# Two of five aggregations with the high and low halves of the right operand in one 512-column matmul

## The diff under test

For L2 and L3B the low and the high part of the right operand lie side by side in one tile (`r0`), and one 512-column matmul multiplies both with the high part of the left block; a second one, 256 columns, adds low times high to the upper half of the bank. The eviction adds the halves: a first pass scales the lower half and adds the term into `u[:, 2]`, a second pass scales the upper half and adds that. The other aggregations and `weigh` take the low part at 256 columns where it was 258.

```diff
--- before.py
+++ after.py
@@ -146,8 +146,9 @@
 
         x_in = sb("x_in", [P, NB, D])
         x = sb("x", [P, NB, D])
-        r_hi = [sb(f"r{k}_hi", [P, NB, RW], F32R) for k in range(2)]
-        r_lo = [sb(f"r{k}_lo", [P, NB, RW], F32R) for k in range(2)]
+        r0 = sb("r0", [P, NB, D + RW], F32R)
+        r_hi = [r0[:, :, D:D + RW], sb("r1_hi", [P, NB, RW], F32R)]
+        r_lo = [r0[:, :, 0:D], sb("r1_lo", [P, NB, D], F32R)]
         adj_in = sb("adj_in", [P, 2, 2, CH])
 
         wm = [sb(f"wm_{s}", [P, FB, D], F32R) for s in ("hi", "lo")]
@@ -159,7 +160,7 @@
         bv_row = sb("bv_row", [P, D])
         bk_row = sb("bk_row", [P, D])
         h = sb("h", [P, HRING, D])
-        u = sb("u", [P, 2, D])
+        u = sb("u", [P, 3, D])
         ident = sb("ident", [P, P])
         bn = sb("bn", [P, NB, 6])
         mv = sb("mv", [P, NB, 2])
@@ -202,6 +203,7 @@
         leaky_done, e3_done = sem("leaky_done"), sem("e3_done")
         mul3_done, whi_done, wlo_done = sem("mul3_done"), sem("whi_done"), sem("wlo_done")
         r3_done, sj_done, esi_done = sem("r3_done"), sem("sj_done"), sem("esi_done")
+        half_done = sem("half_done")
         gh_done, g1_done, own_done = sem("gh_done"), sem("g1_done"), sem("own_done")
         ghi_done, glo_done, glo_late_done = sem("ghi_done"), sem("glo_done"), sem("glo_late_done")
 
@@ -560,8 +562,7 @@
 
             for k in range(2):
                 ve_.memset(r_hi[k][:, :, D:D + 1].bitcast(F32), 1.0)
-                ve_.memset(r_hi[k][:, :, D + 1:RW].bitcast(F32), 0.0)
-                link(ve_.memset(r_lo[k][:, :, D:RW].bitcast(F32), 0.0))
+                link(ve_.memset(r_hi[k][:, :, D + 1:RW].bitcast(F32), 0.0))
             for w in wv:
                 link(ve_.memset(w[:, :, D:RW].bitcast(F32), 0.0))
             link(ve_.memset(ones[:], 1.0))
@@ -635,8 +636,11 @@
                 dve.wait_ge(res_done, i * RES + L2 + j + 1)
                 if j == 0:
                     dve.wait_ge(rden_done, i * RDEN + len(ENDS) + 1)
-                ve_.scalar_tensor_tensor(out=u[:, j % 2], in0=ps[:, j % ACCS, 0:D], scalar=rden[:, j:j + 1],
-                                         in1=term(OWN, j), op0=ALU.mult, op1=ALU.add).then_inc(res_read, 1)
+                ve_.scalar_tensor_tensor(out=u[:, 2], in0=ps[:, j % ACCS, 0:D], scalar=rden[:, j:j + 1],
+                                         in1=term(OWN, j), op0=ALU.mult, op1=ALU.add).then_inc(half_done, 1)
+                dve.wait_ge(half_done, i * 2 * NB + 0 + j + 1)
+                ve_.scalar_tensor_tensor(out=u[:, j % 2], in0=ps[:, j % ACCS, D:2 * D], scalar=rden[:, j:j + 1],
+                                         in1=u[:, 2], op0=ALU.mult, op1=ALU.add).then_inc(res_read, 1)
                 dve.wait_ge(res_read, i * RES + L2 + j + 1)
                 ve_.scalar_tensor_tensor(out=x[:, j], in0=u[:, j % 2], scalar=0.0, in1=x[:, j],
                                          op0=ALU.max, op1=ALU.add).then_inc(x2_done, 1)
@@ -665,8 +669,11 @@
             def res3b(i, j):
                 dve.wait_ge(res_done, i * RES + L3B + j + 1)
                 dve.wait_ge(own_done, i * 2 + j // BPC + 1)
-                ve_.scalar_tensor_tensor(out=u[:, j % 2], in0=ps[:, j % ACCS, 0:D], scalar=rden[:, j:j + 1],
-                                         in1=term(OWN, j), op0=ALU.mult, op1=ALU.add).then_inc(res_read, 1)
+                ve_.scalar_tensor_tensor(out=u[:, 2], in0=ps[:, j % ACCS, 0:D], scalar=rden[:, j:j + 1],
+                                         in1=term(OWN, j), op0=ALU.mult, op1=ALU.add).then_inc(half_done, 1)
+                dve.wait_ge(half_done, i * 2 * NB + NB + j + 1)
+                ve_.scalar_tensor_tensor(out=u[:, j % 2], in0=ps[:, j % ACCS, D:2 * D], scalar=rden[:, j:j + 1],
+                                         in1=u[:, 2], op0=ALU.mult, op1=ALU.add).then_inc(res_read, 1)
                 dve.wait_ge(res_read, i * RES + L3B + j + 1)
                 ve_.scalar_tensor_tensor(out=x[:, j], in0=u[:, j % 2], scalar=0.0, in1=x[:, j],
                                          op0=ALU.max, op1=ALU.add).then_inc(out_done, 1)
@@ -801,7 +808,7 @@
 
             def three(out, a_hi_, a_lo_, b_hi, b_lo, first, last):
                 mm(out, a_hi_, b_hi, start=first, stop=False)
-                mm(out, a_hi_, b_lo, start=False, stop=False)
+                mm(out[:, 0:b_lo.shape[-1]], a_hi_, b_lo, start=False, stop=False)
                 return mm(out, a_lo_, b_hi, start=False, stop=last)
 
             def tr(i, l, j):
@@ -839,9 +846,13 @@
                 n = a + j
                 if m == 0 and n >= ACCS and n - L3A not in range(ACCS):
                     pe.wait_ge(res_read, i * RES + n - ACCS + 1)
-                width = D if a in (L2, L3B) else RW
-                last = three(ps[:, j % ACCS, 0:width], a_hi[:, m, blk(j)], a_lo[:, m, blk(j)],
-                             r_hi[k][:, m, 0:width], r_lo[k][:, m, 0:width], m == 0, m == NB - 1)
+                if a in (L2, L3B):
+                    mm(ps[:, j % ACCS], a_hi[:, m, blk(j)], r0[:, m, 0:2 * D], start=m == 0, stop=False)
+                    last = mm(ps[:, j % ACCS, D:2 * D], a_lo[:, m, blk(j)], r0[:, m, D:2 * D],
+                              start=False, stop=m == NB - 1)
+                else:
+                    last = three(ps[:, j % ACCS, 0:RW], a_hi[:, m, blk(j)], a_lo[:, m, blk(j)],
+                                 r_hi[k][:, m], r_lo[k][:, m], m == 0, m == NB - 1)
                 if m == NB - 1:
                     last.then_inc(res_done, 1)
 
@@ -880,7 +891,7 @@
                     if m == 0 and n >= ACCS:
                         pe.wait_ge(res_read, i * RES + n - ACCS + 1)
                     last = three(ps[:, j, 0:RW], p_hi[:, t % RING, blk(j)], p_lo[:, t % RING, blk(j)],
-                                 r_hi[0][:, m], r_lo[0][:, m], m == 0, m == NB - 1)
+                                 r_hi[0][:, m], r_lo[0][:, m, 0:D], m == 0, m == NB - 1)
                     if m == NB - 1:
                         last.then_inc(res_done, 1)
                     elif j == BPC - 1:
```

## What the kernel has to compute

```python
# layer 1: attention over the adjacency
weight = adj * exp(query @ key.T); x = x + (weight / weight.sum(2)) @ value
# layer 2 (the first plain graph layer)
x = x + (adj @ h) @ w
# layer 3 (the second)
deg = sum(adj, -1); agg = (adj @ h) / maximum(deg, 1e-6)
x = x + relu(concat([h, agg]) @ W.T)
# layer 4: two applications of one transition matrix
e = leaky_relu(sj[:, None, :] + si[:, :, None] + ab)
A = adj * exp(e); T = A / (A.sum(-1) + 1e-12)
H = h @ Wk[0] + bk[0] + (T @ h) @ Wk[1] + bk[1] + (T @ T @ h) @ Wk[2] + bk[2]
x = x + relu(H)
```

## The kernel as it stood

| | |
|---|---|
| median of 3 runs | 1676.3 us (1674.07 to 1677.06) |
| profiled execution, its own time | 1677.33 us |
| its span | 1675.5 us |
| TensorE busy | 1586.9 us, 95% |
| TensorE weight loads | 1466.9 us, 88% |
| VectorE busy | 1051.8 us, 63% |
| ScalarE busy | 799.8 us, 48% |
| GpSimd busy | 601.7 us, 36% |
| mean granted TensorE clock | 0.993 |
| matmuls of lines 803, 804, 805 in the aggregations of L1 to L3B | 2048 each, 588.9, 576.7 and 576.5 us busy |
| eviction of L2 (line 638) | 64 times, median 477 ns |
| eviction of L3B (line 668) | 64 times, median 477 ns |

### Its profile

How to read it: one execution, slowest core, us unless ns; L and a number is a source line. 1 busy time by engine, 2 the same in 40 slices (tenths; PEclk the granted TensorE clock), 3 DMA queues, 4 the chain that set the end, 5 groups by cost and what they waited for, 6 DMA issues and landing times.

```text
span 1675.5 us, 33394 instructions
## 1 busy us (share of the span) xinstructions
PE 1586.9 (95%) x11212; PEld 1466.9 (88%) x11212; DVE 1051.8 (63%) x2443; ACT 799.8 (48%) x1674; POOL 601.7 (36%) x982
## 2 busy tenths in 40 slices
PE   6999989999899998999989999899998999999998
PEld 5799988989889897898978989789897898989988
DVE  4755846558565586646856477563875548655485
ACT  4543735347353463535535364353744437344373
POOL 4633136322362233522335223451235421344213
PEclk9999999999999999999999999999999999989999
DMA  3210312103111021110211111220112202122020
GB/s 126 76 52 1 102 33 71 52 1 102 40 64 51 3 99 53 51 51 26 76 57 49 49 39 63 65 81 9 63 39 78 76 1 76 39 71 70 1 77 26
DMA packets 55998, 90.55 MB, mean 54 GB/s; under 512 B 3328, under 2 KB 22400, under 8 KB 55808
## 3 DMA queue, kind: packets, MB, share of 16 engines
q1 hardware_dynamic: 47360, 79.71, 14.1%
q10 hardware_dynamic: 8448, 8.39, 1.5%
HBM read 79.70 MB, written 8.39 MB: 53 GB/s over the span
## 4 chain that ended last, share of the span: by engine, by line
PE 71%; DVE 12%; issue 7%; ACT 4%; POOL 4%; DMA 0%; DVEq 0%; SPq 0%; POOLq 0%; ACTq 0%
PE ps L803 24%; PE ps L805 22%; PE ps L804 22%; PE ps L813 3%; DVE p_lo L687 3%; POOL rstd L345 2%; DVE p_work L683 2%; ACT p_work L465 1%; DVE bn L578 1%; POOL ve L343 1%; DVE u L638 1%; DVE x L641 1%; DVE x L619 1%; DVE terms L656 1%; ACT r L434 1%
## 5 line engine op out<-in xcount | busy, mean ns | idle before, releaser
L803 PE MATMUL ps<-r_hi,a_hi 128*128 128x256 f32 (+1 forms) x2048 | 588.9, 288 | 3.6 <-DVE a_lo L709 2.0
L804 PE MATMUL ps<-r_lo,a_hi 128*128 128x256 f32 (+1 forms) x2048 | 576.7, 282 | 0.0
L805 PE MATMUL ps<-r_hi,a_lo 128*128 128x256 f32 (+1 forms) x2048 | 576.5, 282 | 0.0
L803 PEld LDWEIGHTS ps<-r_hi,a_hi 128*128 128x128 f32 x2048 | 386.3, 189 | 14.7 <-ACT si L474 3.9
L804 PEld LDWEIGHTS ps<-r_lo,a_hi 128*128 128x128 f32 x2048 | 387.0, 189 | 3.7
L805 PEld LDWEIGHTS ps<-r_hi,a_lo 128*128 128x128 f32 x2048 | 386.7, 189 | 0.0
L343 POOL TENSOR_SCALAR ve<-mv 128x1 f32<-128x1 f32 x264 | 63.8, 242 | 709.3 <-DVE mv L581 698.2
L354 POOL TENSOR_TENSOR a_lo<-adj_in,a_hi 128x1024 fp32r<-128x1024 f32 x64 | 156.5, 2445 | 264.3 <-ACT a_hi L442 264.3
L416 ACT ACTIVATE h<-x,nmr,rstd 128x256 f32<-128x256 f32 x192 | 116.2, 605 | 234.0 <-POOL nmr L348 234.0
L585 DVE TENSOR_TENSOR ht_lo<-ps,ht_hi 128x256 fp32r<-128x256 f32 x264 | 110.7, 419 | 162.6 <-ACT ht_hi L421 162.5
L683 DVE TENSOR_TENSOR p_work<-p_work,adj_in 128x512 f32<-128x512 f32 x128 | 115.9, 906 | 116.8 <-ACT p_work L465 116.2
(11 more groups left out here) (122 smaller groups left out, 3364.9 us busy)
## 6 DMA issues: line engine op xcount, KB each, us to landing
adj_in<-adjT_dram SPq DMA_DIRECT2D x128, 512.0 KB, 3.7
x_in<-x_dram SPq DMA_DIRECT2D x9, 1024.0 KB, 5.4
out_dram<-x ACTq DMA_DIRECT2D x16, 512.0 KB, 3.3
wk_raw<-wk_dram SPq DMA_DIRECT2D x2, 256.0 KB, 6.4
w_raw<-w_dram SPq DMA_DIRECT2D x1, 512.0 KB, 9.4
wk_raw<-wk_dram SPq DMA_DIRECT2D x1, 512.0 KB, 9.9
bk_raw<-bk_dram SPq DMA_DIRECT2D x1, 384.0 KB, 10.8
wq_raw<-wq_dram SPq DMA_DIRECT2D x1, 256.0 KB, 2.9
```

The costliest lines, as they stand in the source:

```text
L803: mm(out, a_hi_, b_hi, start=first, stop=False)
L804: mm(out, a_hi_, b_lo, start=False, stop=False)
L805: return mm(out, a_lo_, b_hi, start=False, stop=last)
```

## Expected

TensorE, busy 95% of the span, was taken to bound most of the kernel, but VectorE's evictions the fourth layer's entry. 1676.3 - 6 + 16 + 2 + 0.5 = 1688.8, less a little for slack: 1688 us, range 1679 to 1696.

## Timing with the edit

The edit cost 0.67% of the run time.

The changed kernel takes 1688.7 us (median of 8 runs, 1682.46 to 1690.28) beside 1675.7 us for the kernel before (8 runs, 1673.73 to 1679.15): a ratio of 1.0067, 95% interval 1.0049 to 1.0084. It is slower by about 11 us by the ratio, by 13 us by the medians, and by 11.9 us in the two profiled spans. The forecast was 1688 us.

What follows compares the result with a forecast made beforehand.

Steps and rivals of the forecast that it cites:

- Three 256-column matmuls to one of 512 and one of 256: In two aggregations, 1024 times: 0.355 us becomes 0.348, 0.007 us less each, about 7 us less in all.
- low parts of 256 columns in place of 258: In the other aggregations, 1536 low-part matmuls lose two columns at 0.45 ns each: about 1.4 us less.
- the rebate for losses: Some of the matmul savings falls into waits and is lost, so 6 us of saving is counted.
- Four of eight evictions on the chain: Second graph layer's hand-over: the first and last three evictions each add 0.51 us, 2.0 us a graph, 16 us.
- The last aggregation and the end: Refilling the just-read first accumulator adds 0.25 us a graph, 2 us; the final eviction adds 0.5 us.
- the direction: Whole kernel: slower by over 0.2%, chance 0.76; within 0.2% 0.12; faster by over 0.2% 0.12.

## Afterwards

### Why the prediction was right in the main, and which terms its sum missed

**The cause.** The kernel is slower because VectorE's second eviction pass lengthens the hand-over from the second graph layer to the fourth layer, the stretch in which VectorE evicts the eight row blocks of the one while TensorE waits for the normalised blocks of the other. With that pass alone, and the matmuls untouched, the kernel took 1701.1 us, beside 1677.0 before; 14.7 us of that lie in this hand-over (10.7) and right behind it (4.0). With the wide matmuls alone, and one pass, it took 1660.3 us. With the new form in that layer alone it took 1693.6, in the last aggregation alone 1673.8.

**Three 256-column matmuls to one of 512 and one of 256: right in the rate, a little large in the sum.** The forecast was 0.348 us for 0.355, and eight pairs took 2.79 us where 24 matmuls took 2.84. The 7 us that this makes in 1024 cases arrived as 4.4 us in the stages concerned, since some of it ends in waits. The forecast also counted 1.4 us for low parts of 256 columns in place of 258. Of that nothing was seen: the stages of the first two layers grew by 1.5 us. They did so by 1.4 to 1.6 us in every kernel that had the narrower low parts, and not at all in the two that only had more passes; whether the width or the new place of the operands does it, no run tells. With the rebate for losses the forecast counted 6 us.

**Four of eight evictions on the chain: right, and the point that carries the forecast.** With the extra pass in the other four blocks only (the second to the fifth), the kernel took 1673.4 us, 0.2% less than the one before. The size was 16 us in the forecast (four times 0.51 us in eight graphs) and 14.7 us by the passes alone. The missing part is at the first block, where the pass moves another VectorE pass away from the power by which GpSimd makes the block's scale, and this then takes 0.55 us in place of 0.81; TensorE's first transpose came 4.47 us after the first eviction's start, and 4.17 before, 0.30 later in place of 0.51.

**The last aggregation and the end: too small.** Forecast 2 us and 0.5 us. By the passes alone the last aggregation's evictions took 3.4 us more; the final one added its 0.5 us. But the forecast counted that 0.5 us once, for the end of the kernel, and the second pass of a graph's last eviction also delays the start of the next turn. From the last eviction's start to the first one of the next graph it was 38.9 us at full clock in the changed kernel and in one whose last row block alone had the new form and the second pass, and 38.4 us with the wide matmuls and one pass. That is 0.51 us in each of seven turns, 3.6 us.

**Missed: the start of each turn of the loop over the graphs.** TensorE stood idle there for 2.7 to 2.9 us before, and for 0.2 to 0.6 us after. Its waits over a turn start at full clock, in the kernel before:

```profile
1058.51 0.38 PE L803 MATMUL ps<-wv_hi,ht_hi 128*128 128x258 f32 x1 [2.78 <-issue]
1062.00 0.50 PE L803 MATMUL ps<-ht_hi,t_hi 128*128 128x512 f32 x1 [1.77 <-issue]
1069.54 0.39 PE L803 MATMUL ps<-r_hi,p_hi 128*128 128x258 f32 x1 [1.00 <-DVE p_lo L687]
```

and in the changed one:

```profile
1476.06 0.39 PE L810 MATMUL ps<-wv_hi,ht_hi 128*128 128x258 f32 x1 [0.27 <-issue]
1479.32 0.50 PE L810 MATMUL ps<-ht_hi,t_hi 128*128 128x512 f32 x1 [1.52 <-issue]
1482.78 0.36 PE L810 MATMUL ps<-wv_hi,ht_hi 128*128 128x258 f32 x1 [0.44 <-DVE r L595]
1488.58 0.39 PE L810 MATMUL ps<-r,p_hi 128*128 128x258 f32 x1 [1.66 <-DVE p_lo L694]
```

Half of the gain is taken back by later waits for VectorE. From the last eviction of a graph to the first of the next it was 40.0 us and is 38.9 at full clock, 1.13 us less in each of seven turns, 7.9 us in all. With one pass per eviction it would be 1.64 us less, 11.5 us in all; the second pass of the last eviction takes the 3.6 us of it that are named above. The cause of the shorter gap is the last row block: with only that one wide, the gap was as short, while the wide form in the second graph layer alone left it at 2.8.

The gap shrank from two sides. TensorE's sequencer met the loop's branch when 16 weight loads and 16 or 17 matmuls were still to start, in all 56 taken branches, and the last of these matmuls now starts 3.0 us after it in place of 1.9. And the branch took 3.6 us in place of 4.8. The taken branch took 4.7 to 4.9 us before, the last one, which isn't taken, 83 ns. The DMA queues show what was moved meanwhile. The kernel before, in the first 2.35 us of the branch that begins at 1462.64 us and in the rest of it (queue: packets, MB, share):

```profile
q10 hardware_dynamic: 525, 0.52, 66.6%
```

```profile
q10 hardware_dynamic: 174, 0.18, 22.3%
q8 instruction: 1, 0.02, 2.4%
```

The changed kernel, in the first 1.5 us of the branch that begins at 1472.49 us:

```profile
q8 instruction: 1, 0.02, 4.2%
```

q8 is the instruction queue that had 8 packets fewer when TensorE had fewer instructions (110 before, 102 after), and q10 carries the output store. In all 56 taken branches in the profiles of the eight kernels (these two and the six experiments) one 16 KB packet of q8 starts inside the branch, and the branch ends 2.3 to 2.8 us after that; the branches that aren't taken have none. With 256 columns in the last block the store runs from 0.4 to 2.5 us after the branch's start, and the packet starts as the store ends, at 2.4 to 2.5 us (in 24 of 28 branches 3 ns ahead of the end of the store's last packet; in the first turn of each of the four kernels 3 to 5 of the store's 528 packets came later, at 3.3 to 3.8 us). With the wide form the branch comes first: ScalarE issued the store at 1473.16 us, 0.67 us after the branch's start, where it had issued it at 1462.14, 0.50 us ahead of it. The packet then starts at 0.9 to 1.1 us, and in four branches, together with the store, at 1.6. From this order of events the author's estimate is that the branch was longer before because its packet stood behind the output store. No run moved the store alone, so no experiment has shown it.

**Missed: the clock.** In the changed kernel TensorE now waits 1.4 us for one transposed block's low part, where it waited 0.56, and behind that wait the granted clock fell in the second, fourth, sixth and eighth graph. The wait alone doesn't decide it: it is as long in the other four graphs, and 1.35 us in every graph with the passes alone, where the clock never fell at this place. The eighth, by the windows (span, busy times, granted clock, DMA share, GB/s):

```profile
1617.00:1620.00 3.00, 3.00 (x11) 2.63 (x11) 2.78 (x9) 3.00 (x11) 0.00 (x0) 0.52 0.00 0
1620.00:1625.00 5.00, 5.00 (x26) 4.02 (x26) 5.00 (x12) 4.36 (x10) 0.00 (x0) 0.95 0.58 172
```

0.52 means the lower level of the granted clock, 0.5, for nearly the whole of the 3 us; at that level 512-column matmuls started 0.427 us apart in this profile, and at full clock 0.232. These four graphs need 29.35 us for the stretch behind the hand-over, the other four 28.16. In the third, fifth and seventh graph the first stretch took 40.0 us in place of 38.9 at the lower clock too. That makes 4 x 1.19 + 3 x 1.1 = 8.1 us; before, three turn starts were 1.1 to 1.5 us longer than the others, 4.1 us. The net is about 4 us in the profiled executions, at nearly the same mean clock (0.993 and 0.992): before, 7 to 10 us at the lower clock made a turn start 1.1 to 1.5 us longer, where TensorE's waits of 6.5 to 6.9 us shrank to 4.4 to 5.5, and now a turn start with 3.4 us of it is 1.1 us longer. Over the runs the time follows the clock as well: 1682.46 us at a mean of 0.998, 1690.28 at 0.992.

**The sum as measured.** 14.7 (passes in the second graph layer) + 3.4 (in the last aggregation) + 0.5 (the end) + 3.6 (passes at the start of the turns) - 4.4 (wide matmuls in their stages) - 11.5 (wide matmuls at the start of the turns) + 1.5 (first two layers) + 4.0 (clock) = 11.8 us, against 11.9 in the two spans. The passes make 22.2 us of this, where the forecast had 18.5, and the wide form gives back 15.9 us, where it had 6. With the 1.5 and 4.0 us that it didn't have, its errors are 3.7 - 9.9 + 1.5 + 4.0 = -0.7 us. So the direction and the hand-over were foreseen, but that the time was met within 1 us is luck: the errors cancelled.

### What to carry to other kernels

Before work is moved from TensorE to the eviction, look for the evictions that lie on the chain at a hand-over between stages: the same pass cost 1.84 us a graph over all eight blocks and nothing in four middle ones, the second to the fifth. A wide form could be kept for those four and for the last row block of a loop's turn; that kernel wasn't tried. At the end of a hardware loop look at what the engine still has queued when its sequencer reaches the branch, and at which transfer starts then: here 16 matmuls in place of 24 in the last row block were enough to cut the gap from 2.8 us to 0.2 to 0.8, as the last matmul then started 3.0 us after the branch's start in place of 1.9 and the branch took 3.6 us in place of 4.8. A store issued half a us ahead of the branch went with a branch that took 1.2 us longer; whether issuing it later pays by itself wasn't tried.

### What was unexpected in the hardware

- A taken loop branch on TensorE took 4.8 us (4.68 to 4.91 in 28 branches) with 256-column matmuls still queued ahead of it, and 3.6 us (3.33 to 3.95 in 28) with 512-column ones. In both cases 16 weight loads and 16 or 17 matmuls had still to start. In the first case the branch's 16 KB instruction packet started 2.4 to 2.5 us into the branch, when the output store's packets ended; in the second 0.9 to 1.1 us into it, before they began, and in four branches at 1.6, together with them.
- GpSimd's 1-column power took 0.81 us beside a VectorE pass with two SBUF inputs and 0.55 us beside one that reads PSUM. In the profile of the kernel before it took 0.81 to 0.82 us all 16 times that it began within a pass `x<-u,x`, 0.87 to 0.88 all 24 times within a pass `p_lo<-p_work,p_hi`, which has two SBUF inputs as well, 0.55 all 16 times within a pass `u<-ps,rden,terms`, and 0.55 all 73 times when no VectorE pass was running as it began. What holds it up, the rows don't show; the 0.26 us are less than the 0.41 us that the pass had still to run when the power of the first row began.
- Four extra passes a graph made a kernel 0.2% faster (1673.4 us beside 1676.5). The power of the first block took 0.26 us less in each graph and that of the last one 0.18 us less, together about 3.5 us; the two profiled spans differ by 4.3 us.
